# Graph network: silu as one ScalarE function, and a reciprocal root in two third-order steps

### Which function is being tuned?

```python
def _layernorm(x, axis=-1, eps=1e-05):
    m = jnp.mean(x, axis=axis, keepdims=True)
    v = jnp.var(x, axis=axis, keepdims=True)
    return (x - m) / jnp.sqrt(v + eps)
...
        def _kan(x, base_weight, spline_weight):
            N, Fin = x.shape
            Fout = base_weight.shape[0]
            grid = _make_grid(Fin, x.dtype)
            bases = _b_splines(x, grid)
            base_out = jax.nn.silu(x) @ base_weight.T
            spline_out = bases.reshape(N, -1) @ spline_weight.reshape(Fout, -1).T
            return base_out + spline_out
...
    h = jnp.maximum(_layernorm(x, axis=-1), 0.0)
    x = x + _L0_gnn_ref(h, src, dst, L0_gnn_W, L0_gnn_b, L0_gnn_gamma, L0_gnn_beta)
    h = jnp.maximum(_layernorm(x, axis=-1), 0.0)
    x = x + _L1_gnn_ref(h, src, dst, edge_weight, L1_gnn_Wk, L1_gnn_bk, L1_gnn_Wq, L1_gnn_bq, L1_gnn_Wv, L1_gnn_bv, L1_gnn_rel_att, L1_gnn_rel_msg)
    h = jnp.maximum(_layernorm(x, axis=-1), 0.0)
    x = x + _L2_gnn_ref(h, src, dst, L2_gnn_kernel, L2_gnn_bias)
    h = jnp.maximum(_layernorm(x, axis=-1), 0.0)
    x = x + _L3_gnn_ref(h, edge_index, L3_gnn_W, L3_gnn_a, L3_gnn_base_weight, L3_gnn_spline_weight)
    return x
```

### Which lines change?

The spline stage's silu was tanh of half the value on ScalarE, then (tanh + 1) times the value on VectorE, with the factor 0.5 in the weights; now ScalarE computes silu, and VectorE's instruction, its semaphore and the factor go. The root was the bit guess and three steps of second order, 13 instructions; now it is a scaled argument, the guess in one instruction and two steps of third order, 10 instructions, all chained. The numbers in the loops' step counts follow.

```diff
--- before.py
+++ after.py
@@ -755,7 +755,7 @@
         steps.inc(v.tensor_scalar(m.rb0[:, :, :], m.b0[:, :, :], 0.0, None, ALU.max))
         steps.inc(v.tensor_scalar(m.rb2[:, :, :], m.b2[:, :, :], 0.0, None, ALU.max))
 
-        steps.inc(v.tensor_scalar(m.w_kan[:, 0, :], base[:, :], 0.5, None, ALU.mult))
+        steps.inc(v.tensor_copy(m.w_kan[:, 0, :], base[:, :]))
 
 
 
@@ -808,15 +808,14 @@
 def norm_rows(v, steps, mean_var, work, rstd, shift):
 
 
-    half, y = work[:, 0, :], rstd
-    steps.inc(v.tensor_scalar(half, mean_var[:, :, 1], -0.5, -0.5 * EPS, ALU.mult, ALU.add))
-    steps.link(v.tensor_scalar(y, mean_var[:, :, 1], EPS, None, ALU.add))
-    steps.link(v.tensor_scalar(y.bitcast(I32), y.bitcast(I32), 1, None, ALU.logical_shift_right))
-    steps.link(v.tensor_scalar(y.bitcast(I32), y.bitcast(I32), -1.0, float(0x5f3759df), ALU.mult, ALU.add))
-    for _ in range(3):
-        steps.link(v.tensor_tensor(work[:, 1, :], y, y, ALU.mult))
-        steps.link(v.tensor_tensor(work[:, 1, :], work[:, 1, :], half, ALU.mult))
-        steps.link(v.scalar_tensor_tensor(y, work[:, 1, :], 1.5, y, ALU.add, ALU.mult))
+    scaled, power, y = work[:, 0, :], work[:, 1, :], rstd
+    steps.link(v.tensor_scalar(scaled, mean_var[:, :, 1], EPS, (64.0 / 9.0) ** 2, ALU.add, ALU.mult))
+    steps.link(v.tensor_scalar(y.bitcast(I32), scaled.bitcast(I32), -0.5, float(0x5f3759df), ALU.mult, ALU.add))
+    for step_scale in (1.0, 9.0 / 64.0):
+        steps.link(v.tensor_tensor(power, y, y, ALU.mult))
+        steps.link(v.scalar_tensor_tensor(power, power, step_scale, scaled, ALU.mult, ALU.mult))
+        steps.link(v.scalar_tensor_tensor(power, power, -10.0 / 3.0, power, ALU.add, ALU.mult))
+        steps.link(v.scalar_tensor_tensor(y, power, 5.0, y, ALU.add, ALU.mult))
     return v.scalar_tensor_tensor(shift, mean_var[:, :, 0], -1.0, y, ALU.mult, ALU.mult)
 
 
@@ -917,7 +916,7 @@
                     normalise(i, slot)
                     if not (first and slot == 0):
                         sums(i * DEEP + (slot - 1), (slot - 1) % DEEP)
-            turns(dve, body, steps, DEEP * (3 * G + 13), count=FOURS)
+            turns(dve, body, steps, DEEP * (3 * G + 10), count=FOURS)
             sums(NG - 1, DEEP - 1)
 
 
@@ -1377,7 +1376,7 @@
                     normalise(i, slot, first)
                     if not first:
                         score(i - 1, slot)
-            turns(dve, body, steps, 2 * (3 + 2 * G + 2 * G + 13 + 9))
+            turns(dve, body, steps, 2 * (3 + 2 * G + 2 * G + 10 + 9))
             score(PAIRS - 1, 0)
             score(PAIRS - 1, 1)
 
@@ -1870,8 +1869,8 @@
         val = [ctx.enter_context(nc.psum_tensor(f"kan_val{i}", [P, 8, D], F32)) for i in (0, 1)]
         val_rows = [b[:, :, :].rearrange("p g d -> p (g d)") for b in val]
         dots = ctx.enter_context(nc.psum_tensor("kan_dots", [P, 512], F32))
-        s_step, s_x3, s_norm, s_h, s_turned, s_ht, s_tanh, s_silu, s_near, s_square, s_cube, s_dots, s_taken, s_mult, s_kept, s_made = (
-            sem(n) for n in ("step", "x3_made", "norm", "h_made", "h_turned", "ht_made", "tanh_made", "silu_made",
+        s_step, s_x3, s_norm, s_h, s_turned, s_ht, s_silu, s_near, s_square, s_cube, s_dots, s_taken, s_mult, s_kept, s_made = (
+            sem(n) for n in ("step", "x3_made", "norm", "h_made", "h_turned", "ht_made", "silu_made",
                              "near_made", "squared", "cubed", "dots_made", "dots_taken", "multiplied", "values_kept", "constants_made"))
         s_hd = [m.lasting_sem(f"kan_hd_in{i}") for i in (0, 1)]
         s_yd = [sem(f"yd_in{i}") for i in (0, 1)]
@@ -1965,8 +1964,6 @@
 
                 for n in range(DVE_KNOTS):
                     near(n)
-                dve.wait_ge(s_tanh, g + 1)
-                v.scalar_tensor_tensor(silu[:, :], silu[:, :], 1.0, ht[slot][:, :], ALU.add, ALU.mult).then_inc(s_silu, 1)
                 for n in range(KNOTS):
                     dve.wait_ge(s_square, g * KNOTS + (n + 1))
                     source = near_dve[n] if n < DVE_KNOTS else near_act[n % 2]
@@ -2010,7 +2007,7 @@
                 act.wait_ge(s_ht, g + 1)
                 if not first:
                     act.wait_ge(s_mult, g * parts - (parts - 1))
-                nc.scalar.activation(silu[:, :], ht[slot][:, :], ACT.Tanh, scale=0.5).then_inc(s_tanh, 1)
+                nc.scalar.activation(silu[:, :], ht[slot][:, :], ACT.Silu).then_inc(s_silu, 1)
 
                 def near(n):
                     a = n - DVE_KNOTS
```

### What does the profiler show before the change?

One profiled execution on the slowest core, in us unless ns is written; L12 is line 12 of the kernel. 1 busy time (PEld: TensorE's weight loads), 2 busy tenths in 40 slices (PEclk: granted clock), 3 DMA queues, 4 the chain that ended last, 5 costly groups with the idle time before them and its releaser, 6 DMA issues. The chain is left out here.

```text
span 3659.7 us, 31935 instructions
## 1 busy us (share of the span) xinstructions
PE 1467.6 (40%) x6906; PEld 1063.0 (29%) x6906; DVE 2478.9 (68%) x7109; ACT 1040.4 (28%) x1913; POOL 2571.6 (70%) x2382
## 2 busy tenths in 40 slices
PE   0154002666000045555500000029964767775763
PEld 0033002554000044554500000016642434443653
DVE  6677887553876767777688266637647999995542
ACT  0000333221000044444411000014425777774000
POOL 6672775777788777777577767767737777770676
PEclk9998556887555566666755555555556888887555
DMA  8392442111777532333166022224435454440232
GB/s 349 108 385 56 109 103 63 40 38 39 265 272 268 189 100 87 98 98 101 51 216 223 1 79 86 81 76 151 149 98 113 104 118 107 106 119 22 90 95 72
DMA packets 182687, 450.49 MB, mean 123 GB/s; under 512 B 54336, under 2 KB 84549, under 8 KB 182578
## 3 DMA queue, kind: packets, MB, share of 16 engines
q1 hardware_dynamic: 90568, 247.27, 19.8%
q0 software_dynamic: 75264, 124.63, 14.4%
q10 hardware_dynamic: 16746, 77.48, 5.4%
HBM read 221.05 MB, written 232.72 MB: 124 GB/s over the span
## 5 line engine op out<-in xcount | busy, mean ns | idle before, releaser
L794 POOL DMA_INDIRECT out_x<-f_row,tail_idx x392 | 416.6, 1063 | 244.7 <-issue 118.7
L786 POOL DMA_INDIRECT dense_xd<-in_x,dst_idx x196 | 264.8, 1351 | 76.6 <-issue 59.8
L794 POOL DMA_INDIRECT h_table<-t_d,tail_idx x196 | 226.0, 1153 | 92.0 <-issue 57.5
L1428 PE MATMUL at_turned<-ident,at_h 128*128 128x128 f32 x392 | 95.4, 419 | 465.1 <-ACT at_h L1394 412.7
L934 POOL DMA_INDIRECT node_dst<-node_table,dst_idx x196 | 213.2, 1088 | 94.6 <-issue 62.3
L927 POOL DMA_INDIRECT node_table<-node_src,tail_idx x196 | 233.9, 1193 | 59.7 <-issue 59.7
L2086 PE MATMUL kan_val<-kan_cube,w_kan 128*128 128x512 f32 (+1 forms) x672 | 274.7, 567 | 0.0
L786 POOL DMA_INDIRECT kan_ys<-out_x,src_idx x196 | 228.9, 1168 | 59.8 <-issue 59.1
L786 POOL DMA_INDIRECT l_got<-wide_rows,edge_no x196 | 185.1, 944 | 115.3 <-issue 59.1
L1897 POOL DMA_INDIRECT kan_hd<-d_rows,node_dst x196 | 222.2, 1134 | 60.0 <-issue 60.0
L786 POOL DMA_INDIRECT l_yd<-out_x,dst_idx x196 | 193.1, 985 | 69.3 <-issue 59.4
(11 more groups left out here) (384 smaller groups left out, 5531.6 us busy)
## 6 DMA issues: line engine op xcount, KB each, us to landing
bulk_rows<-in_x SPq DMA_DIRECT2D x55, 896.0 KB, 5.7
out_x<-bulk_rows ACTq DMA_DIRECT2D x55, 896.0 KB, 4.7
h_table<-more_zeros SPq DMA_DIRECT2D x36, 704.0 KB
h_table<-table_zeros SPq DMA_DIRECT2D x35, 704.0 KB
x_src<-l_got SPq DMA_DIRECT2D x28, 448.0 KB, 3.1
x_dst<-dense_xd ACTq DMA_DIRECT2D x28, 448.0 KB, 2.6
at_xs<-x_src SPq DMA_DIRECT2D x28, 448.0 KB, 3.8
at_xd<-x_dst SPq DMA_DIRECT2D x28, 448.0 KB
```

What stands on the lines that cost most here:

```text
L786: pool.indirect_dma_start(out[:, k, :], None, table, bass.IndirectOffsetOnAxis(ap=idx[:, t:t + 1], axis=0)).then_inc(sem, 16)
L794: pool.indirect_dma_start(table, bass.IndirectOffsetOnAxis(ap=idx[:, t:t + 1], axis=0), rows[:, k, :], None, bounds_check=N - 1, oob_is_er ...
L1428: ins = nc.tensor.transpose(turned_rows[:, k * D:(k + 1) * D], h[:, side * G + k, :], m.ident[:, :])
```

### What were the times without the change?

| | before |
|---|---|
| median of 3 runs | 3660.3 us (3660.23 to 3666.07) |
| profiled execution, time and span | 3661.37 us, 3659.7 us |
| PE, busy | 1467.6 us (40%) |
| VectorE (DVE), busy | 2478.9 us (68%) |
| ScalarE (ACT), busy | 1040.4 us (28%) |
| GpSimd (POOL), busy | 2571.6 us (70%) |
| mean granted TensorE clock | 0.657 of full speed |

### What happened to the run time?

Change in run time: -0.3%.

| | before | with the change |
|---|---|---|
| median, same chip | 3663.2 us | 3650.88 us |
| ratio, 95% interval | | 0.997 (0.9958 to 0.9981) |
| profiled execution, span | 3659.7 us | 3652.8 us |
| VectorE busy | 2478.9 us | 2415.0 us |
| spline stage, first gather to VectorE's first product of the last stage | 662.2 us | 650.1 us |

The change is faster by about 12 us, 0.3%; the forecast was 3644 us. VectorE lost 63.9 us of work, five times as much as the time that was won. In the profiled pair the spline stage gave 12.1 us (2721.6 to 3383.8 us before, 2726.8 to 3376.9 us after) and began 5.2 us later; the other stages differ by some microseconds either way.

What follows compares the result with a forecast made beforehand. VectorE and ScalarE together were taken to set the spline stage's pace, with GpSimd equally full. Root 15, stage end 3 and drains 1 us made 19 us at most, cut to 16: forecast 3644 us, range 3622 to 3662 us.

Steps and rivals of the forecast that it cites:

- the root in the spline stage: On VectorE's path in the spline stage, the shorter reciprocal root saves 27 x 0.55 = 15 us.
- the end of the stage: At the spline stage's end, TensorE's shorter wait for silu is worth about 3 us.
- Taking the product with tanh from VectorE: Spline stage: the 1.07 us product is off the path; cubes then wait for ScalarE's squares, gaining at most 0.1 us a turn.
- The root saves 0.55 us a turn: Reciprocal root on VectorE: 13 small instructions become 10, two overlapped before; at 0.21 us each chained, about 0.55 us a turn goes.
- The same saving in the first sum and in the attention stage: There GpSimd's transfers go back to back, so the root's saving is worth perhaps 1 us, in the drains.
- GpSimd, equally full, may not follow all the way: Spline stage: GpSimd is as full as VectorE, so the sum of 19 us at most was taken as 16.
- GpSimd's lack of any wait but issue: Spline stage: gathers 0.31 us apart, waiting only for issue, were read as GpSimd being as full as VectorE.
- The prediction's other sign: A spline turn takes 20.69 us late in the stage, without gathers left, as before; so VectorE and ScalarE set the pace.
- The risk that shifted products meet the gathers worse: One more stretch of gathers beside VectorE products, 0.76 us x 28 in one stage, gives about 3668 us; slower had chance 0.10.

### Why was the prediction right, and where its sizes were off?

The prediction was right in direction, in its mechanism and in its range: faster, 3644 us forecast, 3650.88 us measured. What makes the gain is the shorter chain of the reciprocal root on VectorE in the spline stage: with the root alone, and tanh and its product kept, the turn of that stage fell from 20.69 to 20.28 us, and the kernel took 3653.86 us (ratio 0.9979, 0.997 to 0.9989). With silu on ScalarE alone the kernel took 3663.16 us (ratio 1.0003, 0.9994 to 1.0013): nothing. Of the terms that made up the forecast (15 + 3 + 1 us, cut to 16), the root in the spline stage was put too high (15 us, 10.6 us measured), and the end of the stage, put at 3 us, gave nothing.

1. *Taking the product with tanh from VectorE is worth at most 0.1 us a turn.* Right. VectorE's cubes need ScalarE's squares, and the chain of squares begins with VectorE's first knot, not with silu. The product filled a gap of the chain. Without it the fourth cube starts at the same 6.10 us behind the first knot, and with silu alone the waits for squares rise from 37.0 to 62.2 us. A second product put in behind the first overran the gap: the turn rose by 0.71 us, and ScalarE's wait for the fourth cube from 0.32 to 1.01 us.

2. *The root saves 0.55 us a turn.* This term was too large: it saves 0.41 us. From the root's first instruction to the shift before the change, and after it, in the timelines:

```profile
3009.22 0.17 DVE L812 TENSOR_SCALAR kan_work<-kan_mv 128x14 f32<-128x14 f32 x1
...
3010.01 0.17 DVE L817 TENSOR_TENSOR kan_work<-kan_rstd 128x14 f32<-128x14 f32 x1
...
3011.89 0.17 DVE L820 SCALAR_TENSOR_TENSOR kan_shift<-kan_mv,kan_rstd 128x14 f32<-128x14 f32 x1
```

```profile
2988.58 0.17 DVE L812 TENSOR_SCALAR kan_work<-kan_mv 128x14 f32<-128x14 f32 x1
2988.79 0.34 DVE L813 TENSOR_SCALAR kan_rstd<-kan_work 128x14 int32<-128x14 int32 x1
2989.17 0.17 DVE L815 TENSOR_TENSOR kan_work<-kan_rstd 128x14 f32<-128x14 f32 x1
...
2990.84 0.17 DVE L819 SCALAR_TENSOR_TENSOR kan_shift<-kan_mv,kan_rstd 128x14 f32<-128x14 f32 x1
```

The steps went from nine instructions to eight: 1.88 to 1.67 us. The preparation went from 0.79 to only 0.59 us, since two of its instructions overlapped before and the one guess instruction now takes 0.34 us. It takes 0.17 us in the last turn, when no gathers run (3293.12 us), so the other half appears only while gathers run beside it. From the first group's first knot to the last group's last knot the saving came to 10.6 us (546.5 to 535.9 us), not 15; these are most of the 12.1 us that the stage gave.

3. *The end of the stage gains 3 us, since silu is ready earlier.* This step failed: from the start of the last group's last knot to the start of the last copy of the product sums it is 15.4 us before and 16.0 us after. TensorE, no longer held by silu, finished its group earlier and then stood still for 3.35 us until ScalarE freed its bank (before, 1.11 us there and 0.92 us for silu), and behind that pause its clock was low. TensorE in stretches around that point (us, busy, granted clock, DMA), before, after, and in the changed kernel with one third-order step less in the spline stage's root:

```profile
3318.00:3323.00 5.00, 3.03 (x23) 1.00 0.00 0
3323.00:3327.00 4.00, 3.94 (x6) 0.57 0.00 0
3327.00:3331.00 4.00, 4.00 (x12) 1.00 0.00 0
```

```profile
3309.00:3313.00 4.00, 0.65 (x3) 1.00 0.00 0
...
3315.00:3321.00 6.00, 6.00 (x12) 0.50 0.00 0
3321.00:3323.00 2.00, 2.00 (x6) 0.82 0.00 0
```

```profile
3309.00:3313.00 4.00, 3.05 (x9) 1.00 0.00 0
...
3315.00:3321.00 6.00, 6.00 (x24) 1.00 0.00 0
```

The stretch at about half the full clock (1.2 of 2.4 GHz) lasts over 6 us after the change and under 4 us before it, and what the earlier start gave went into slower products: 12 of them in 6 us, where the kernel with the step less has 24. That kernel has silu on ScalarE too, but there TensorE paused only 1.62 us at this point, its clock stayed at the full level, and the same distance took 12.6 us, 2.8 us less than before. With silu on ScalarE alone the pause was 3.38 us, the clock was at half again for over 6 us, and the distance was 16.0 us. So the 3 us are there when the clock stays up, and the low clock took them. These are single traces; what decides whether the clock falls was not tested.

4. *The same saving in the first sum and in the attention stage is worth next to nothing.* Right. There GpSimd sets the pace, and VectorE's time came back as waits for gathered rows, of which it has one in each of the 28 turns. The attention stage, waits of VectorE (us in total, times, longest), before and after:

```profile
DVE at_hg L1324 <- DMA at_hg<-h_table,src_idx: 124.6, 28, 10.0
```

```profile
DVE at_hg L1323 <- DMA at_hg<-h_table,src_idx: 139.9, 28, 11.0
```

That is 15.3 us more; in the first sum it is 37.7 to 52.3 us, 14.6 us more. Neither stage became shorter: from the first shift to the last the attention stage took 521.1 us before and 522.8 us after, the first sum 236.4 and 237.5 us. So two thirds of what the root saved is off the path.

5. *GpSimd, equally full, may not follow all the way.* It followed this change to 20.29 us, but it goes no further: with one more third-order step left out of the spline stage's root (its row norm is off there) 0.83 us less a turn was asked of VectorE, and the kernel took 3652.29 us, the same as with the change; VectorE's waits for gathered rows rose from 10.0 to 30.3 us. Before the change VectorE, with ScalarE's squares, set the turn; after it GpSimd is the next bound, at once. The prediction took GpSimd's lack of any wait but issue for fullness at 20.69 us; that reading was too strong. In the traces with turns of 20.70, 20.29 and (with the second product) 21.40 us GpSimd's gathers followed each other almost without any other wait: against 14 gathers of 1.25 us (17.5 us) they were stretched by 3.2, 2.8 and 3.9 us a turn, so they filled whatever turn VectorE set. What shows that VectorE set it is that it waited for gathered rows only three times in the stage (10.2 us), all of them ahead of the first full turn. The prediction's other sign, the turn late in the stage without gathers, holds for half of that turn only: its last gather starts at 3290.97 us.

6. *The risk that shifted products meet the gathers worse* did not come true in the spline stage: the mean gathers went from 1134 and 1168 ns to 1129 and 1108 ns. (The price that the prediction set on it is a little off: 0.76 us x 28 on top of the forecast is 3665 us, not 3668.)

The other table that silu needs cost one table load more (1283 ns) ahead of the next exponential, in a wait of ScalarE that was 14.7 us long even behind it. The Trainium skill's page "ScalarE: Activation LUTs", section "Table sets: the hidden batching unit", lists tanh in the same set as exp; the traces agree, since exp behind tanh had no load in this place, and exp behind silu has one.

### What carries over to other kernels?

An engine that is busy for a whole turn is not on the path with each of its instructions: look for the wait for another engine that follows the instruction, since what is taken out ahead of such a wait is given back in it. Before a saving is multiplied by its count, ask for every stage whether the engine that is made faster already waits for another one in its turns: VectorE waited for gathered rows in each of the 28 turns of the two stages where the root's saving was lost, and in none of the full turns of the one where it counted. That GpSimd has no waits but issue does not tell the stages apart, since that was so in all three. Where two engines are full at nearly the same pace, the gain ends at the second one; here a further cut of the first was worth nothing in the turns (20.31 us against 20.29).

### What did the runs show of the hardware?

Gathers that GpSimd issues are stretched beside VectorE's large products, and VectorE's are not. GpSimd and VectorE of the kernel before:

```profile
2994.50 0.95 POOL L786 DMA_INDIRECT kan_ys<-out_x,src_idx  x1 [0.30 <-issue]
...
2995.56 3.08 DVE L1973 TENSOR_TENSOR kan_cube<-kan_cube,kan_near_dve 128x896 f32<-128x896 f32 x3
...
2995.75 1.70 POOL L786 DMA_INDIRECT kan_ys<-out_x,src_idx  x1 [0.30 <-issue]
...
2997.76 1.70 POOL L786 DMA_INDIRECT kan_ys<-out_x,src_idx  x1 [0.30 <-issue]
```

A gather takes 0.94 us alone and 1.70 us beside three products in a row, each of which keeps its 1.08 us. With a second product put in, so that more of them follow each other, three gathers in a row took 1.70 us there instead of two. Fourteen unstretched gathers with their gaps would take 14 x 1.25 = 17.5 us of the turn; the turn is 20.3 us where GpSimd sets it, so some 2.8 us of it are stretch. The Trainium skill's page "SBUF — State Buffer", section "SBUF: two separate sides", tells of a port pair that VectorE and GpSimd lock against each other, with two SBUF inputs of a VectorE instruction, against a GpSimd instruction that reads SBUF, as one case. The stretched gathers, which read their row numbers from SBUF, agree with it; that the products were never held in turn does not show a lock in the other direction, and no run here took all the products away from the gathers to test it.
